# Second norm and four neighbour lists of a graph inside its projection stage

## What was changed

The second norm of graph b-1 and the lists of tiles 0 to 3 of graph b become one generator that starts in the projection stage of graph b: a nominal 24.0 us of it after the second hT copy, 1.0 us after each q eviction, and what is left beside the pairs of block 0. Block 1 keeps the lists of tiles 4 to 6 and gets the sum of the weights. The order of loads on SyncE changes with it: the store of the table and the loads of rows 2 to 5 are issued ahead of the adjacency load of their block.

```diff
--- before.py
+++ after.py
@@ -744,16 +744,18 @@
             for b in range(S.B):
                 for i in range(S.T):
                     n = b * S.T + i
-                    if n + 2 < S.B * S.T:
-                        load_adj(n + 2)
                     if i == 0:
                         if b:
                             store_table(b - 1)
                         load_row(b, 2)
                         load_row(b, 3)
                     if i == 1:
-                        for t in range(4, TILES):
-                            load_row(b, t)
+                        load_row(b, 4)
+                        load_row(b, 5)
+                    if n + 2 < S.B * S.T:
+                        load_adj(n + 2)
+                    if i == 1:
+                        load_row(b, 6)
                         load_row(b + 1, 0)
                         load_row(b + 1, 1)
                     if b:
@@ -1031,13 +1033,15 @@
 
 
                 if i == 0:
-                    yield from list_tile(b, 0)
-                    yield from list_tile(b, 1)
+                    if b:
+                        yield from normalise_graph(b - 1)
+                    for t in range(4):
+                        yield from list_tile(b, t)
+                if i == 1:
+                    for t in range(4, TILES):
+                        yield from list_tile(b, t)
                     if b:
                         yield from sum_weights(b - 1)
-                if i == 1:
-                    for t in range(2, TILES):
-                        yield from list_tile(b, t)
                 if b:
                     for t in range(SORTED[i], SORTED[i + 1]):
                         yield from sort_tile(b - 1, t)
@@ -1078,7 +1082,7 @@
 
             top_lists = list_tops()
             for b in range(S.B):
-                work = normalise_graph(b - 1) if b else iter(())
+                work = beside(b, 0)
                 for j in range(JOBS):
                     if by_act(j):
                         continue
@@ -1091,16 +1095,15 @@
                         i = nc.vector.tensor_tensor(qT[:, pair, half * BANK:(half + 1) * BANK], bank(j % 8),
                                                     g0[:, half * BANK:(half + 1) * BANK], ALU.mult)
                     i.then_inc(job_read_v, 1)
-                    if j >= 2:
-                        advance(work, 1.5)
+                    if j >= 1:
+                        advance(work, 24.0 if j == 1 else 1.0)
                 v.wait_ge(job_read_a, b * JA + JA)
-                advance(work, 100.0)
                 make_bias(b * S.T)
                 take_max(b, 0, 0)
                 take_max(b, 0, 1)
                 for p in range(PAIRS):
                     i, hp = divmod(p, S.HP)
-                    if hp == 0:
+                    if hp == 0 and i:
                         work = beside(b, i)
                     if hp == S.HP - 1 and i + 1 < S.T:
                         make_bias(b * S.T + i + 1)
```

## The computation

```python
# attention layer (8 heads of 64)
h = relu(layernorm(x))
qkv = einsum('bnc,kc->bnk', h, W_qkv)
attn = g0 * (q @ k^T * SCALE) + g1 * adj          # g0, g1 = exp(h @ W_gamma.T + b_gamma)
x = x + softmax(attn) @ v @ W_proj.T + b_proj
# neighbour layer
h = relu(layernorm(x))                            # "the second norm"
s = sort(where(neighbour, h[None], inf), axis=2)  # per node, over its thinned neighbours
agg = sum over tau in (.25, .5, .75) of WTS * quantile(s, tau)
x = x + (relu((h + agg) @ W1 + b1) @ W2 + b2) * mask
```

## Where the time went without the edit

| | |
|---|---|
| time, median of 3 runs | 5467.49 us (5465.41 to 5469.45) |
| the profiled execution: its own time, span | 5469.23 us, 5467.4 us |
| TensorE matmul busy | 2483.5 us (45%) |
| VectorE busy | 4018.2 us (73%) |
| ScalarE busy | 1508.5 us (28%) |
| GpSimd busy | 1616.7 us (30%) |

### One profiled run, no edit

One profiled execution on the slowest core, in us unless ns is written; L12 is line 12 of the kernel. 1 busy time (PEld: TensorE's weight loads), 2 busy tenths in 40 slices (PEclk: granted clock), 3 DMA queues, 4 the chain that ended last, 5 costly groups with the idle time before them and its releaser, 6 DMA issues. The chain is left out here.

```text
span 5467.4 us, 50922 instructions
## 1 busy us (share of the span) xinstructions
PE 2483.5 (45%) x16403; PEld 1552.4 (28%) x16403; DVE 4018.2 (73%) x7742; ACT 1508.5 (28%) x2347; POOL 1616.7 (30%) x1533
## 2 busy tenths in 40 slices
PE   1111158876776876776776776776400000000005
PEld 0101126543443444444444444444300000000003
DVE  6776626588689689689689689689682799998752
ACT  1333316443343343343343343343300000000000
POOL 0111100034034034034034034034267830288331
PEclk5555559787787787787777787777755555555555
DMA  2323111021021021021021021021012640011000
GB/s 59 92 92 92 54 23 30 10 47 27 6 46 27 9 45 24 11 41 29 12 41 27 18 41 28 16 37 26 13 21 46 56 26 0 8 22 21 10 10 21
DMA packets 232002, 173.01 MB, mean 32 GB/s; under 512 B 179060, under 2 KB 179124, under 8 KB 231348
## 3 DMA queue, kind: packets, MB, share of 16 engines
q0 software_dynamic: 51072, 63.94, 7.5%
q1 hardware_dynamic: 82848, 95.21, 6.3%
q10 hardware_dynamic: 97812, 10.56, 2.4%
HBM read 139.46 MB, written 30.13 MB: 31 GB/s over the span
## 5 line engine op out<-in xcount | busy, mean ns | idle before, releaser
L779 POOL DMA_INDIRECT slots<-graph_table,n_index x798 | 787.8, 987 | 2375.6 <-DMA feature_table<-k_h 1256.0
L829 PE MATMUL ps_att<-kT,qT 64*128 64x512 f32 x2048 | 761.7, 881 | 786.0 <-DVE neg_max L1053 764.9
L904 ACT ACTIVATE prob<-neg,neg_max 128x1024 f32<-128x1024 f32 x512 | 588.4, 1149 | 1124.2 <-DVE neg_max L1053 1122.1
L1053 DVE CUSTOM_DVE_ANT_0 neg<-ps_att,bias_t 128x1024 f32<-128x1024 f32 x512 | 606.1, 1221 | 256.6 <-PE ps_att L829 233.8
L1646 PE MATMUL ps_mlp<-k_ident,mix 128*64 128x128 f32 x64 | 15.3, 420 | 1440.9 <-ACT mix L1666 1440.9
L910 ACT COPY probT<-ps_att 128x1024 f32<-128x1024 f32 x512 | 515.0, 1006 | 560.1 <-PE ps_att L840 559.3
L840 PE MATMUL ps_att<-k_ident,prob 128*128 128x128 f32 x4096 | 633.5, 304 | 56.0 <-ACT probT L910 56.0
L840 PEld LDWEIGHTS ps_att<-k_ident,prob 128*128 128x128 f32 x4096 | 505.5, 156 | 393.8 <-issue 363.4
L829 PEld LDWEIGHTS ps_att<-kT,qT 64*128 64x128 f32 x2048 | 244.0, 256 | 1056.5 <-DVE neg_max L1053 814.7
L852 PE MATMUL ps_att<-probT,vals 128*64 128x128 f32 x8192 | 517.9, 280 | 8.8 <-ACT probT L910 8.8
L1427 POOL DMA_INDIRECT gvals<-feature_table,n_index x309 | 390.5, 1264 | 402.8 <-DVEq L1509 308.9
(11 more groups left out here) (210 smaller groups left out, 4675.7 us busy)
## 6 DMA issues: line engine op xcount, KB each, us to landing
iadj<-in_adj SPq DMA_DIRECT2D x64, 512.0 KB, 4.2
adj_t<-in_adj SPq DMA_DIRECT2D x64, 512.0 KB, 3.7
row<-ranked_rows SPq DMA_DIRECT2D x56, 256.0 KB, 2.7
slots<-graph_table,n_index POOLq DMA_INDIRECT x798
gvals<-feature_table,n_index POOLq DMA_INDIRECT x309, 2.7
top_row<-ranked_rows SPq DMA_DIRECT2D x88, 32.0 KB
gstage<-feature_table,n_index POOLq DMA_INDIRECT x151, 2.7
k_x<-in_x SPq DMA_DIRECT2D x8, 256.0 KB, 6.1
```

What stands on the lines that cost most here:

```text
L779: nc.gpsimd.indirect_dma_start(out=slots[n % 2][:, s * S.C:(s + 1) * S.C], out_offset=None, in_=d["graph_table"][b], in_offset=bass.Indire ...
L829: last = nc.tensor.matmul(bank(2 * e + half), qT[r:r + S.D, hp, i * P:(i + 1) * P], kT[r:r + S.D, hp, half * BANK:(half + 1) * BANK], star ...
L904: nc.scalar.activation(prob[e][:], neg[e][:], ACT.Exp, scale=-1.0, bias=neg_max[u][:, h:h + 1], accum_out=row_sum[u][:, h:h + 1]).then_inc ...
L1053: nc.vector.tensor_tensor_reduce(out=neg[e][:], in0=bank(2 * e, 2), in1=bias_t[u][:], scale=-1.0, scalar=3.0e38, op0=ALU.add, op1=ALU.min, ...
```

## Measured

Faster: a run takes 2.7% less time than it did.

| | before | after |
|---|---|---|
| time, median of 4 runs each | 5466.45 us (5464.62 to 5469.45) | 5322.18 us (5316.09 to 5325.01) |
| ratio to the kernel before, 95% interval | | 0.9734 (0.9717 to 0.9751) |
| span of the profiled execution | 5467.4 us | 5322.2 us |

A forecast was written before the change was run, and what follows sets the result against it. TensorE was taken to bound the projection stage and VectorE the first two blocks; 19 us a graph there plus about 1 us from the stage, over eight graphs, gave 160 us less: 5307 us, range 5280 to 5370 us.

The forecast's parts named there:

- TensorE bounds the projection stage, VectorE the first two blocks: Projection stage: TensorE sets the pace, VectorE idles 36.3 us before the first q result; first two blocks: VectorE sets it.
- Freed pairs fall to 6.0 us and one long pair of 12 us is left, 54 us in place of 73.1 us: Blocks 0 and 1: seven pairs at 6.0 us and one at 12 us make 54 us, 19 us less than 73.1 us.
- The slower outcome: Two scans per step between q evictions, and TensorE at a lower clock needing 9.1 us a pair: 5563 us, chance 0.04.
- The stage gets no longer and may lose a microsecond: Projection stage: with one scan between q evictions, the 14.4 us from first q eviction to bias may lose a microsecond.
- The sum 0.69 + 1.3 against 1.7: Between q results: an eviction of 0.69 us plus one scan of 1.3 us, against a q result about every 1.7 us.
- A graph saves 20 us: Per graph: 19 us less in the first two blocks and about 1 us from the projection stage; eight graphs give 160 us.
- the prediction's eight pairs: First two blocks: the pairs from the maximum at 2338.14 to the one at 2411.28, 73.1 us before, forecast at 54 us.
- The earlier gather is worth nothing: The earlier table starts the gathers some 40 us sooner; the prediction priced this at nothing.

## Afterwards

### Why the prediction was right, and what it mis-sized

The main cause of the 144 us: four of the seven neighbour lists of each graph moved from pairs in which TensorE waited for VectorE into a stretch of 36 us in which VectorE waited for TensorE. The first two blocks of a graph fell from 73.5 us to 53.0 us. With these lists alone moved, and the norm left where it was, the kernel took 5315.6 us (0.9730 of the time before, interval 0.9715 to 0.9744); with the norm alone moved, and the gather started early, it took 5455.3 us (0.9983, interval 0.9973 to 0.9992). With two lists moved in place of four, and norm, gather and loads as in the changed kernel, it took 5387.2 us, about half of the gain.

- *TensorE bounds the projection stage, VectorE the first two blocks.* Right. With the added work VectorE still idled 10.6 us before the first q result, where it had idled 36.3 us, and the first q result came 37.5 us after the hT copy (VectorE's copy of the transposes at the start of the stage), where it had come after 37.6 us. In block 0 VectorE then waited 3.2 to 3.5 us for TensorE in each pair behind the first, and over four of these pairs TensorE's matmuls were busy for 22.03 of 23.22 us.
- *Freed pairs fall to 6.0 us and one long pair of 12 us is left, 54 us in place of 73.1 us.* Right: 53.2 us, with pairs of 5.6 to 6.3 us and one of 12.2 us. TensorE's clock did not stand against it: the granted clock over the pairs of these blocks was 0.94 (before: 0.86), in the rows below, after first, then before:

```profile
2264.00:2317.00 53.00, 45.65 (x379) 30.35 (x380) 34.56 (x59) 33.59 (x50) 13.43 (x15) 0.94 0.24 52
```
```profile
2333.00:2406.00 73.00, 54.08 (x416) 34.77 (x416) 59.14 (x89) 34.59 (x51) 45.73 (x48) 0.86 0.39 61
```

  (From the left: the window, its length, busy time of TensorE's matmuls and weight loads, VectorE, ScalarE and GpSimd, the granted clock, the DMA share and GB/s.) The slower outcome did not come about in either of its conditions: each step between the q evictions took one scan, not two, and the pairs did not stay at 9.1 us at a lower clock.
- *The stage gets no longer and may lose a microsecond.* This is the term that was mis-sized. From the first q eviction to the bias it grew from 14.4 us to 16.5 us; from the hT copy to the first maximum it was 56.4 us, 0.4 us more than before. An eviction with a scan behind it came every 2.0 to 2.2 us, while TensorE delivers a q result every 1.7 us. The sum 0.69 + 1.3 against 1.7 was in the prediction; that the excess adds up over seven intervals was not followed through. The last of the eight evictions ended 52.7 us after the hT copy (before, 52.1 us; with no scan between them, 50.2 us), and 0.1 us after its end TensorE started the first scores:

```profile
2260.18 3.59 PE L831 MATMUL ps_att<-kT,qT 64*128 64x512 f32 x8 [3.36 <-issue]
```

  The one scan more between the last eviction and the bias ran beside these scores, so it lengthens the 16.5 us but hardly the stage. With no scan between the q evictions the stretch from the hT copy to the first maximum fell to 54.0 us and the kernel took 5302.1 us (0.9705, interval 0.9691 to 0.9718). Nor do the gains of norm and lists add up: with the norm alone moved the stretch was 54.1 us, with the lists alone 55.9 us and with both 56.4 us, because scans took the norm's place between the evictions.
- *A graph saves 20 us.* It saved 17.5 us as the mean of graphs 1 to 6. Blocks 0 and 1 gave 20.5 us, of which the next pair took 1.4 us back (the first of block 2: it took 4.5 us before, and takes 5.9 us now like the others); the prediction's eight pairs already included that one, and its 19 us for them came out as 19.1 us. The other 1.6 us lie in block 7 with the stage behind it, 0.4 us of them in the stretch from the hT copy to the first maximum; of the rest, 0.9 us is block 7's first pair (4.5 us before, 5.3 us after; 4.5 us again with no scan between the q evictions), and why it grew was not settled. So a graph saved 19.1 less 1.6 us where 19 and 1 us were forecast; eight times 17.5 us is 140 us, against the 144 us measured. With no scan between the q evictions a graph saved 19.9 us.
- *The earlier gather is worth nothing.* Right as far as the runs show: with the lists moved and the gather left late (54.4 us behind the hT copy, against 14.4 us), the blocks that sort what it brings took 236.1 us a graph, against 236.5 us with the early gather.

The Trainium skill, page "Perfetto Trace Analysis", section "Optimization Strategy", says that where the most contended engine changes over time, performance may be improved by interleaving those regimes. The trace agrees: VectorE was 73% busy over the span before and 76% after, with the same 4018 and 4019 us of work.

### What to carry to other kernels

Look for a stretch in which the engine that sets the pace elsewhere waits for another one, and move to it the work whose inputs are ready by then; the gain is counted in the pairs that the work leaves, down to the pace of the next engine, here from about 11 us to 5.9 us a pair. Do not slice such work into the gaps of a stream that sets the stage's end unless eviction and slice together fit the producer's interval: 0.69 + 1.3 us against 1.7 us cost 2 us a graph. Letting all of it run ahead of the stream did not, though it ran over the first q result by 0.9 us: VectorE had caught up at the third.

### What the runs showed of the hardware

TensorE ran the projection stage at half its clock although its matmuls filled it. Windows of the kernel before, in the same columns as above:

```profile
2284.00:2298.00 14.00, 14.00 (x21) 6.20 (x22) 0.00 (x0) 4.37 (x8) 0.00 (x0) 0.50 0.01 1
2298.00:2312.00 14.00, 14.00 (x18) 5.51 (x17) 0.00 (x0) 4.69 (x8) 0.00 (x0) 0.50 0.00 0
```

Matmuls were busy for 14.00 of 14 us at a granted clock of 0.50 (1.2 GHz), while the pairs of blocks 0 and 1, with matmuls busy for 45.65 of 53 us after the change, ran at 0.94. The Trainium skill, page "TensorE: Matmul & The Clock Gate", section "What's actually happening", says that the throttled state is the default and that activity releases it; in this stage the trace does not agree, and no run here shows why. In the pairs, eight score matmuls with operands of the same shape as those of q took 3.79 us at a granted clock of 0.50 (from 2603.01) and 1.99 us at 1.00 (from 2611.63); an estimate from these two is that at the full clock the stage would leave VectorE about half of the time. No run had the stage at that clock.
